# Logits in another bank one pair later, a combine in two pieces, column-tiled projections and reordered transfers

**Profile.** How to read it: one execution, slowest core, us unless ns; L and a number is a source line. 1 busy time by engine, 2 the same in 40 slices (tenths; PEclk the granted TensorE clock), 3 DMA queues, 4 the chain that set the end, 5 groups by cost and what they waited for, 6 DMA issues and landing times.

```text
span 1165.2 us, 41157 instructions
## 1 busy us (share of the span) xinstructions
PE 1021.5 (88%) x17952; PEld 493.6 (42%) x17952; DVE 904.0 (78%) x1760; ACT 796.0 (68%) x882; POOL 457.1 (39%) x411
## 2 busy tenths in 40 slices
PE   2498989889898998989899898998989899898996
PEld 1134435354443544435354443534435344443534
DVE  8788797787788778787777788877787787788771
ACT  0368676676867668676675867667666675867683
POOL 4454251624426253351624426262351624416121
PEclk9699999999999999999999999999989999999999
DMA  1763747456284554647456274653637456274530
GB/s 58 144 126 84 149 96 134 89 107 124 69 161 81 118 102 98 140 82 134 89 107 124 71 161 85 124 110 81 137 81 145 79 111 120 69 155 77 107 72 21
DMA packets 114172, 122.96 MB, mean 106 GB/s; under 512 B 19053, under 2 KB 80877, under 8 KB 113886
## 3 DMA queue, kind: packets, MB, share of 16 engines
q1 hardware_dynamic: 113994, 120.33, 51.6%
HBM read 10.24 MB, written 4.19 MB: 12 GB/s over the span
## 4 chain that ended last, share of the span: by engine, by line
PE 63%; DVE 19%; ACT 14%; issue 2%; SPq 1%; POOL 0%; DMA 0%; ACTq 0%; DVEq 0%
PE ring L906 15%; ACT arena L535 10%; PE u_bank L918 9%; PE g_bank L918 8%; DVE mx L682 7%; PE s_bank L884 5%; PE g_bank L957 4%; PE ring L941 4%; PE c_bank L928 4%; PE u_bank L957 3%; PE u_bank L845 3%; DVE gated L705 3%; DVE v_dg L672 2%; ACT L535 2%; DVE xn L607 2%
## 5 line engine op out<-in xcount | busy, mean ns | idle before, releaser
L550 ACT ACTIVATE arena<-ring 128x1024 f32<-128x1024 f32 x512 | 498.0, 1021 | 281.1 <-PE ring L906 281.0
L456 POOL TENSOR_TENSOR gated<-gated 128x512 f32<-128x512 f32 x128 | 174.6, 1364 | 498.0 <-DVE gated L705 496.8
L906 PE MATMUL ring<-t_st,w_st 99*32 99x512 bf16 x4096 | 282.3, 388 | 0.0
L535 ACT ACTIVATE arena<-ring 128x1024 f32<-128x1024 f32 (+1 forms) x256 | 216.8, 927 | 43.8 <-PE ring L941 43.6
L682 DVE TENSOR_REDUCE mx<-s_bank 128x1 f32<-128x512 f32 (+1 forms) x256 | 159.5, 623 | 74.2 <-PE s_bank L884 71.4
L906 PEld LDWEIGHTS ring<-t_st,w_st 99*32 99x32 bf16 x4096 | 115.5, 98 | 195.0 <-issue 102.8
L682 DVE TENSOR_REDUCE mx<-c_bank 128x2 f32<-128x384 f32 (+1 forms) x384 | 165.6, 459 | 0.0
L941 PE MATMUL ring<-q_st,k_st 64*64 64x64 bf16 (+2 forms) x4096 | 100.0, 216 | 52.1 <-ACT arena L535 46.6
L918 PE MATMUL g_bank<-arena,weights 128*32 128x512 f32 x1024 | 143.3, 633 | 0.0
L918 PE MATMUL u_bank<-arena,weights 128*32 128x512 f32 x1024 | 137.4, 604 | 0.0
L705 DVE SCALAR_TENSOR_TENSOR gated<-u_bank,first,gated 128x512 f32<-128x512 f32 x128 | 96.0, 750 | 39.0 <-PE u_bank L918 35.4
(11 more groups left out here) (115 smaller groups left out, 1303.2 us busy)
## 6 DMA issues: line engine op xcount, KB each, us to landing
gated<-gates SPq DMA_DIRECT2D x256, 256.0 KB, 5.4
t_st<-t_parts SPq DMA_DIRECT2D x96, 128.0 KB, 4.6
q_st<-q_parts SPq DMA_DIRECT2D x96, 128.0 KB
k_st<-k_parts SPq DMA_DIRECT2D x96, 128.0 KB, 2.6
xt<-in_x SPq DMA_DIRECT2D x16, 256.0 KB, 5.1
y<-in_x SPq DMA_DIRECT2D x16, 256.0 KB, 3.2
out<-y SPq DMA_DIRECT2D x16, 256.0 KB, 5.6
q_st<-m_parts SPq DMA_DIRECT2D x192, 4.0 KB, 2.2
```

The source lines that it names most:

```text
L456: nc.gpsimd.tensor_tensor(gated[:, 2 * j, :], gated[:, 2 * j, :], gated[:, 2 * j + 1, :], ALU.add).then_inc(halves_added, 1)
L535: nc.scalar.activation(prob_half[g // 4][:, g % 4, at:at + UNIT_WIDTH[n]], src, ACT.Exp).then_inc(prob_ready, 1)
L550: nc.scalar.activation(hid[:, gi % G_RING, :, :], ring[:, gi % 2, :, :], ACT.Gelu).then_inc(hid_ready, 1)
L906: ins = mm(ring[32 * q:32 * (q + 1), gi % 2, a, :], w1_st[:, t * P + 32 * q:t * P + 32 * (q + 1)], t_st[p][:, h, :], start=True, stop=True)
```

**Timings so far.**

- median of 3 runs (lowest to highest): 1167.74 us (1167.57 to 1172.51)
- the profiled execution: 1167.34 us, span 1165.2 us, mean granted clock 0.964
- busy PE, DVE, ACT, POOL: 1021.5 (88%), 904.0 (78%), 796.0 (68%), 457.1 us (39%)
- chain that ended last, by engine: PE 63%, DVE 19%, ACT 14%
- PE idle before the logits (L851), all of it: 27.8 us, of which 26.8 in 15 waits for `gated` L705
- PE idle before the shifted scores (L941), for ACT L535: 46.6 us in 96 waits, longest 1.1
- granted clock 566.30 to 570.80, and 570.80 to 575.00: 0.62, and 1.00
- granted clock 505.90 to 512.00, 512.00 to 516.40, 516.40 to 526.40: 1.00, 0.94, 0.86

**Computes.**

```python
x = L0_attn_x                       # (16, 512, 128) f32
xn = layernorm(x)
# attention: Dh = 8, H = 16, nb = 8 blocks of BZ = 64
q, k, v = heads(xn @ Wq + bq), heads(xn @ Wk + bk), heads(xn @ Wv + bv)
att0 = einsum('bhqd,bhkd->bhqk', qb[:, :, 0], k) * scale      # block 0 sees all 512 keys
out0 = einsum('bhqk,bhkd->bhqd', softmax(att0), v)
# block i >= 1 sees the blocks i-1, i, i+1 (no i+1 for the last)
p = softmax(where(valid, einsum('bhnqd,bhnwkd->bhnqwk', qb[:, :, 1:], kw) * scale, -inf))
outw = einsum('bhnqwk,bhnwkd->bhnqd', p, vw)
attn = concat(out0, outw) @ Wo_attn + bo_attn
# experts: t are tokens x 8 heads, HD = 16, E = 16, I = 64, K = 2
t = (xn @ Wm + bm).reshape(-1, 16)
w = softmax(t @ expert_emb)
topw, topi = top_k(w, 2)
hmid = gelu(einsum('td,edi->tei', t, W1) + b1)                # exact gelu, all experts
eo = einsum('tei,eio->teo', hmid, W2) + b2
comb = (take(eo, topi) * topw).sum(1)
return x + attn + comb.reshape(...) @ Wo_ffn + bo_ffn
```

**Modification.** The logits move from pair 12 to pair 13 and from bank U to bank G. The combine of the experts is issued in two halves, after the third and the fifth group of shifted scores, and the last three second layers are issued two and one, instead of one each. Attention takes a fourth block ahead of the first scores. The projections are cut in four column tiles. The splitting of the transposed maxima makes its second part straight from PSUM. SyncE issues the first maxima ahead of the copies of `t`, and the copies of `q` in the softmax phase ahead of those of `k`.

```diff
@@ -79,17 +79,19 @@
 
 
 LAG = 3
-ATTEND_AT = {0: (0, 1, 2), 1: (3, 4, 5), 2: (6, 7)}
+ATTEND_AT = {0: (0, 1, 2, 3), 1: (4, 5), 2: (6, 7)}
 TURN_O0, TURN_O1, VALUES, TURN_BACK, OUT = 1, 3, 4, 5, 6
 STATS, NORM = 0, 2
 TURN_XN, PROJ_T, PROJ_Q, PROJ_K = 7, 8, 9, 10
-MAX0, LOGITS = 11, 12
+MAX0, LOGITS = 11, 13
+
+SECONDS_AT = {0: (13, 14), 1: (15,)}
 
 
 
 S, C, U, G = range(4)
 PLACE = {"o0": U, "o1": G, "values": U, "back": G, "out": U, "xn": G, "t": U, "q": G, "k": U, "max0": G,
-         "logits": U, "max1": S, "att0": U, "att1": G, "comb": C, "gates0": S, "gates1": C}
+         "logits": G, "max1": S, "att0": U, "att1": G, "comb": C, "gates0": S, "gates1": C}
 
 
 def place(use):
@@ -345,6 +347,7 @@
                 uses.phase(uses_of_softmax(more))
                 place_max(1, p)
                 if more:
+                    restack_q(1 - p)
                     restack_k(1 - p)
                 load_y(b)
                 if more:
@@ -359,12 +362,10 @@
                     sp.wait_ge(xn_ready, xn_s.up(NT))
                     if early2:
                         load_x(b + 2)
+                place_max(0, p)
                 if early:
                     wait(sp, ring_full, ring_s.now)
                     restack_t(1 - p)
-                place_max(0, p)
-                if early:
-                    restack_q(1 - p)
                 ring_s.up(GROUPS + 2 * NG)
 
             def prologue():
@@ -512,7 +513,7 @@
 
             def gate_exp(logits_free):
 
-                act.wait_ge(u_free, logits_free)
+                act.wait_ge(g_free, logits_free)
                 nc.scalar.activation(pz[:, :], z[:, :], ACT.Exp).then_inc(pz_ready, 1)
 
             def take_q():
@@ -624,10 +625,10 @@
 
             def take_logits():
 
-                dve.wait_ge(u_full, uses.full("logits"))
-                zp = u_bank[:, :].rearrange("p (r e) -> p r e", r=R)
+                dve.wait_ge(g_full, uses.full("logits"))
+                zp = g_bank[:, :].rearrange("p (r e) -> p r e", r=R)
                 link(nc.vector.tensor_reduce(per_head(0, False), zp, AX.X, ALU.max))
-                nc.vector.tensor_tensor(by_expert(z), zp, per_head(0), ALU.subtract).then_inc(u_free, 1)
+                nc.vector.tensor_tensor(by_expert(z), zp, per_head(0), ALU.subtract).then_inc(g_free, 1)
 
             def keep_first(one, n):
 
@@ -690,8 +691,8 @@
                 wait(dve, m_in[h], m_in_s.now)
                 src, parts = banks[at][0:MXR, 0:P], m_parts[:, h, :, :]
                 link(nc.vector.tensor_copy(parts[:, 0, :], src))
-                link(nc.vector.tensor_tensor(m_tmp[:, :], src, parts[:, 0, :], ALU.subtract))
-                nc.vector.tensor_copy(parts[:, 1, :], m_tmp[:, :]).then_inc(free[at], 1)
+                nc.vector.tensor_tensor(parts[:, 1, :], src, parts[:, 0, :], ALU.subtract)
+                nc.vector.tensor_tensor(m_tmp[:, :], src, parts[:, 0, :], ALU.subtract).then_inc(free[at], 1)
                 dve.wait_ge(free[at], uses.full(f"max{h}"))
                 nc.vector.tensor_tensor(parts[:, 2, :], m_tmp[:, :], parts[:, 1, :], ALU.subtract).then_inc(m_split, 1)
                 dve.wait_ge(m_split, m_s.up())
@@ -738,7 +739,7 @@
                 m_in_s.up(16 * 6)
                 gate_half(PAIRS - 3)
                 if more:
-                    dve.wait_ge(u_free, z_made)
+                    dve.wait_ge(g_free, z_made)
                     route_first()
                 gate_half(PAIRS - 2)
                 if more:
@@ -798,7 +799,7 @@
                     for ab, ms in ((half, slice(0, STRAIGHT)), (1 - half, slice(STRAIGHT, NBK))):
                         nc.vector.memset(v_dg[rows, ms, :, 16 * ab + AD:16 * ab + AD + 1], 1.0).then_inc(made, 1)
                 take_logits()
-                dve.wait_ge(u_free, uses.full("logits"))
+                dve.wait_ge(g_free, uses.full("logits"))
                 dve.wait_ge(rows_in, 16)
                 route_first()
                 route_second()
@@ -842,14 +843,17 @@
                 at = place(use)
                 pe.wait_ge(g_free, uses.full("xn"))
                 claim(use)
-                mm(banks[at][:, :], weight[:, :], xnT[:, :], start=True, stop=True).then_inc(full[at], 1)
+                for q in range(4):
+                    cols = slice(32 * q, 32 * (q + 1))
+                    ins = mm(banks[at][cols, :], weight[:, cols], xnT[:, :], start=True, stop=True)
+                ins.then_inc(full[at], 1)
 
             def logits():
                 pe.wait_ge(u_free, uses.full("t"))
                 claim("logits")
                 for j in range(NT):
-                    ins = mm(u_bank[:, j * P:(j + 1) * P], t32[:, j * P:(j + 1) * P], emb_sb[:, :], start=True, stop=True)
-                ins.then_inc(u_full, 1)
+                    ins = mm(g_bank[:, j * P:(j + 1) * P], t32[:, j * P:(j + 1) * P], emb_sb[:, :], start=True, stop=True)
+                ins.then_inc(g_full, 1)
 
             def turn_gates():
                 pe.wait_ge(gate_ready, gate_s.up())
@@ -919,15 +923,16 @@
                              start=True, stop=True)
                 ins.then_inc(full[at], 1)
 
-            def combine():
-
-                claim("comb")
-                for group in range(2):
-                    pe.wait_ge(halves_added, added_s.up(FH // 2))
-                    for q in range(4):
-                        ins = mm(c_bank[32 * q:32 * (q + 1), :], head_sum[:, group, :], gated[:, 8 * group + 2 * q, :],
-                                 start=(group == 0), stop=(group == 1), skip_group_check=True)
-                ins.then_inc(c_full, 1)
+            def combine(group):
+
+                if group == 0:
+                    claim("comb")
+                pe.wait_ge(halves_added, added_s.up(FH // 2))
+                for q in range(4):
+                    ins = mm(c_bank[32 * q:32 * (q + 1), :], head_sum[:, group, :], gated[:, 8 * group + 2 * q, :],
+                             start=(group == 0), stop=(group == 1), skip_group_check=True)
+                if group == 1:
+                    ins.then_inc(c_full, 1)
 
             def shifted(g, n, p):
 
@@ -1003,10 +1008,12 @@
                         else:
                             pe.wait_ge(prob_ready, prob_s.at(2 * g + n - 1))
                         shifted(g, n, p)
-                    if g < LAG:
-                        second(PAIRS - LAG + g)
+                    for n in SECONDS_AT.get(g, ()):
+                        second(n)
+                    if g == 2:
+                        combine(0)
                     if g == 4:
-                        combine()
+                        combine(1)
                         pe.wait_ge(prob_ready, prob_s.at(8))
                     if g >= 4:
                         attend(0, [2 * (g - 4), 2 * (g - 4) + 1])
```

**Effect.** The kernel now needs 4.3% less time.

| | before | after |
|---|---|---|
| median, beside each other on the same chip | 1170.12 us (1167.57 to 1172.92, 4 runs) | 1120.37 us (1118.92 to 1121.40, 4 runs) |
| profiled execution: span, mean granted clock | 1165.2 us, 0.964 | 1116.8 us, 0.986 |
| busy PE, DVE, ACT, POOL | 1021.5, 904.0, 796.0, 457.1 us | 996.3, 875.9, 796.9, 438.3 us |
| TensorE idle before the logits, for the gate product | 26.8 us, 15 times | 4.1 us, 15 times |
| TensorE idle before the combine, for GpSimd's addition | none listed | 12.0 us, 15 times |

The ratio is 0.957, with a 95% interval of 0.954 to 0.961.

The account below looks back on a forecast made before the run. TensorE was taken to set the pace where the next logits are made, VectorE around the maxima. 1167.7 - 50 - 21 - 3 + 7 gave about 1101, raised to 1107 us; range 1084 to 1140 in 8 of 10 cases.

Parts of the forecast that it names:

- The logits: Next pair's logits on TensorE, moved one pair on to another bank: 3.5 us saved, 15 times, some 50 us.
- the wait: TensorE before the logits, for VectorE's gate product: 1.77 us falls to some 0.4, saving 1.4 us each time.
- The clock: Second layer, hidden layer and logits after the wait: the granted clock holds, saving 2.1 us each time.
- The projections: Projections on TensorE, cut in column tiles: perhaps 0.06 us saved each, 3 us in all.
- The combine: Softmax stretch, combine of 3.33 us split in two halves: some 1.3 us saved, 16 times, 21 us.
- Attention ahead of the first scores: One more block there starts VectorE's maxima half a microsecond later, where VectorE sets the pace: up to 7 us lost.
- The feared way to the other side: Key copies behind query copies land six or seven microseconds late every batch: near 1185 us; slower by over 0.5%: 0.06.
- The allowance of 6 us: Whole kernel: VectorE and GpSimd may take back some of the gain, so 1107 us instead of about 1101.

**Why the prediction came near, and where it was off.**

The range held the measured 1120.4 us, and the two mechanisms behind the largest term, a shorter wait before the logits and a clock that holds, came as forecast; the saving of the split combine did not.

The main cause of the gain (1170.1 to 1120.4 us) is two lines of the change: the second part of the transposed maxima is made from PSUM instead of from a copy in SBUF. Put alone into the kernel before, they brought it to 1135.9 us, a ratio of 0.968 where the whole change has 0.957. Taken out of the kernel after, they cost 26 us (1146.6); in the profiled executions 20 us more lay in the GELU phases and 11 in softmax phases of which more ran long, and no run shows why.

**The logits.** Forecast: their wait of 1.77 us falls to 0.4 because they use another bank, whose gate product comes earlier by a faster splitting, and the clock holds; 3.5 us in each of 15 phases, 50 us. Measured: the wait fell to 0.27, and the GELU phases together are 46.9 us shorter, of which 9.5 belong to the projections; some 37 are left for the logits, 23 for the wait (1.5 us, 15 times) and 14 for the clock. The forecast put the gain to the move and the splitting together. The runs part them. In an inner GELU phase in which the clock held, the new splitting alone brings 50.35 us to 49.12; the move brings another 0.28 (with the logits put back the phase took 48.53 instead of 48.25, the kernel 1126.9 us). With the 0.59 us of the projections this makes the whole 2.10 us from 50.35 to 48.25, so nothing is left there for the reordered transfers, which no run takes out alone.

**Why the old splitting was long.** Its last two steps read and wrote SBUF while GpSimd worked on q: they took 0.58 and 1.27 us, ending 0.07 and 0.15 us after a step of GpSimd. With GpSimd's work on q cut to 16 columns, and the old splitting kept, they took 0.21 and 0.28, the inner GELU phase 49.01 us and the kernel 1130.9. The Trainium skill, SBUF — State Buffer, section Who interferes with whom, says that a VectorE instruction with two SBUF inputs contends with a GpSimd instruction that reads SBUF, that one in a two-port mode contends with GpSimd and the first of the two to issue holds the shared ports for its whole instruction, and that one with at most one SBUF input outside those modes does not contend. The trace agrees: in the kernel after, the two subtractions from PSUM took 0.28 and 0.27 us beside GpSimd's 1.04 us step, and the subtraction with both inputs in SBUF was the one that took 1.27 before; whether the cast, 0.58 us, ran in a two-port mode no run shows.

**The clock.** Forecast: behind each wait of 1.77 us 2.1 us are lost, 15 times. Measured: after a wait of the same length some phases of the kernel before kept a granted clock of 1.00 (second layer 1.06 us) and some did not (1.94 us, the granted clock 0.62 on average over 4.5 us, so mostly at 1.2 GHz instead of 2.4). Of 14 inner phases 9 were long, by 1.6 us: about 14 us in sum, not 31. After the change none was. This term was too large.

**The projections.** Forecast, without a working: 0.06 us each, 3 us. Measured: 0.20 us each, 0.16 because the second layer behind the projection begins sooner and 0.04 because the hidden layers behind that do. With whole projections the inner GELU phase took 0.59 us more, all of them 9.5 us, and the kernel 1136.9 us, 16.5 more; the rest lies in softmax phases that ran long (8.8 us in the profiled executions), and why is not shown. What counts is the distance to the next group, 1.05 us after a whole projection and 0.89 after one in column tiles; the durations listed for the two hardly differ (1.12 and 1.07). The Trainium skill, TensorEngine Tiling (Array Packing), section Key Properties, says that changing the tiling mode drains TensorE; a second layer in tiles of 32 columns follows the projection, which has the same form only when it is tiled, so the trace agrees in sign; no run here separates the drain from the rest.

**The combine.** Forecast: cut in two it saves 1.3 us in each of 16 softmax phases, 21 us. Measured: 2.7 us over all of them, and none of it in a phase at full clock, which took 17.52 us before and 17.51 after. This is the step that failed, and twice. The 3.33 us came from a phase at the lower clock (by the rows of that phase itself, the addition ending 0.6 us after the combine began, 1.1 us rather than 1.3 could be saved); at full clock the whole combine took 1.96 us. And its end was set by GpSimd's addition already: before, the second half loaded its weights at 240.63, after waiting for an addition that ended at 240.58; after, TensorE waits 0.80 us for that addition and then needs 1.06 us, 1.86 where it had needed 1.96. With the second half put behind two blocks of attention, so that TensorE works while GpSimd adds, the kernel took 1106.8 us and its softmax phases 12.6 us less, 8 of them by 0.53 us in each phase and most of the rest because fewer phases ran long.

**Attention ahead of the first scores.** Forecast: up to 7 us lost. Measured: none. From the start of the first hidden layer to the transposing of the attention's output it took 16.11 us before (526.32 to 542.43) and 16.12 after (508.25 to 524.37): the half microsecond given at the first pair came back at the second, which had two blocks left instead of three. VectorE did not set the pace there: it had waited 0.68 us for the scores that follow (at 533.43), and after the change it waited 0.24 (at 515.36).

**The keys behind the queries on the queue.** The feared way to the other side did not come: TensorE waited for keys once in the whole run, 3.7 us. (Six or seven microseconds in each of 15 batches would have made 1190 to 1206 of the sum of 1101, more than the 1185 named.)

The sum was 1101 us. The combine fell short of it by 18 us and the clock by 17; the attention that cost nothing (7), the projections (6) and the wait (2) gave part of that back. So the forecast came near in part because terms that were wrong by 35 us one way and by 15 the other partly cancelled. The allowance of 6 us that made it 1107 was too small; the range, 1084 to 1140, held the 1120.4 measured.

**What to carry to other kernels.**

When an engine is late at a wait, look at the steps behind which its release stands, and compare each step's duration with the same step elsewhere in the trace: here 1.27 us against 0.28 for the same shape pointed at the cause. In these runs VectorE stayed clear of GpSimd where it read PSUM again instead of its own copy in SBUF.

Size a term by a phase at the clock that the kernel will have, and ask for each wait that is to vanish what the next release would be: cutting the combine in two only put GpSimd's addition in its place.

**What the runs showed of the hardware that was not expected.**

Waits of the same length were followed by a fall of the clock in some phases and not in others. Before, the wait of 1.77 us was, in 9 of 14 inner GELU phases. In the kernel after, the softmax phases alternate strictly between 17.5 and 19.02 us, the granted clock from 299.70 to 302.00 being 0.75 in a long one and from 233.60 to 236.00 1.00 in a short one, both with the same 0.80 us of wait. How many were long changed with edits in the GELU phase: 7 of 15 after, 13 with whole projections, 15 with the old splitting. In the kernel after these falls are worth 1.5 us each, so the 8 that separate 7 from 15 are 12 us; what decides which phases have them stays open.
